# Decoder layers on one core: the router's selection moved into the projection's phase, softmax outputs transposed from PSUM, a norm one slot sooner, a first gather sooner

### What is the reference?

```python
# x, ctx: (16, 256, 256) f32, 16 heads, T = 4096 tokens
h = layernorm(x + self_attention(x))                # heads of 16
h = layernorm(h + cross_attention(h, ctx) @ Wu + bu)
logits = h @ router_w.T                             # 8 experts
top, ids = top_k(logits, 2); share = softmax(top)
h = layernorm(h + sum(share * expert[ids](h)))      # 256 -> 1024 -> gelu -> 256
g = gelu(mix(h) @ Wg.T); r, k, v = mix(h) @ Wr.T, mix(h) @ Wk.T, mix(h) @ Wv.T
y = groupnorm((r @ k) * decay_weights @ v)          # linear attention, mix: token shift
h = layernorm(h + (y * g) @ Wo.T)
h = layernorm(h + window_attention(h, ctx, ctx))    # band of 128 keys each side
out = layernorm(h + gated_experts(h))
```

### What was edited?

Four parts. "post" computes the logits of block n - 1 after the projection of block n + 1, from the transposed block that it keeps in SBUF, and selects with max and max_index; it stores the top values and their indices once, and no transposed copy. "moe" loads these two tensors in place of the transposed activations. In self and window attention ScalarE's copy of the output is gone, and VectorE transposes straight from PSUM; TensorE's next product waits for that transpose. In "rwkv" the statistics, scales and normalisation of the next block stand one slot earlier, as do the copy of its transpose and the difference of shifted rows; and the engines begin when 7 of the 18 constant loads have landed and wait for the other 11 before the second step.

```diff
 phase_core (self and window)
-                pe.wait_ge(o_copied, quad + 1)
+                if quad:
+                    pe.wait_ge(turned, quad)
...
-                dve.wait_ge(o_copied, n + 2)
-                nc.vector.transpose(o_turned[:, j % 2], o_sb[:, j % 2]).then_inc(turned, 1)
+                dve.wait_ge(pv_done, n + 3)
+                nc.vector.transpose(o_turned[:, j % 2], o_ps[:]).then_inc(turned, 1)
...
-            def copy_out(quad):
-                act.wait_ge(pv_done, quad + 3)
-                act.wait_ge(o_ready, quad + 1)
-                nc.scalar.activation(o_sb[:, quad % 2], o_ps[:], ACT.Copy).then_inc(o_copied, 1)
 phase_post
+            sp.wait_ge(top_i_done, NBLK)
+            sp.dma_start(tops, top[:].rearrange("p t e -> p (t e)")).then_inc(tops_stored, 16)
+            sp.dma_start(top_ids, top_i[:].rearrange("p t e -> p (t e)")).then_inc(tops_stored, 16)
+            sp.wait_ge(tops_stored, 32)
...
+            def logits(n):
+                pe.wait_ge(xT_out, n + 2)
+                if n:
+                    pe.wait_ge(lg_out, n)
+                for t in range(TPB):
+                    for k in range(KD):
+                        mm = nc.tensor.matmul(lg_ps[:, t * NE:(t + 1) * NE], xoT[:, n % 2, k, t * P:(t + 1) * P],
+                                              rw[:, k], start=(k == 0), stop=(k == KD - 1))
+                mm.then_inc(lg_done, 1)
+
             def body(i, s, last):
+                n = i * 2 + s
+                if not last:
                     project(i + s, 1 - s)
+                if n:
+                    logits(n - 1)
+                pe.wait_ge(normed, n + 1)
+                pe.wait_ge(xT_out, n + 1)
...
+            logits(NBLK - 1)
...
+                if n > 1:
+                    select(n - 2)
+
+            def select(b):
+                dve.wait_ge(lg_done, b + 1)
+                nc.vector.tensor_copy(scores[:, b * TPB:(b + 1) * TPB].rearrange("p t e -> p (t e)"),
+                                      lg_ps[:, 0:TPB * NE]).then_inc(lg_out, 1)
+                dve.wait_ge(lg_out, b + 1)
+                for t in range(b * TPB, (b + 1) * TPB):
+                    op = nc.vector.max(out=top[:, t], in_=scores[:, t])
+                op.then_inc(top_done, 1)
+                dve.wait_ge(top_done, b + 1)
+                for t in range(b * TPB, (b + 1) * TPB):
+                    op = nc.vector.max_index(out=top_i[:, t], in_max=top[:, t], in_values=scores[:, t])
+                op.then_inc(top_i_done, 1)
...
-                    act.dma_start(x_outT[:, tok].rearrange("(k p) n -> p k n", p=P), xoT[:, s])\
-                        .then_inc(stored[s], 16)
 phase_moe
+            sp.dma_start(top[:].rearrange("p t e -> p (t e)"), tops).then_inc(selected, 16)
+            sp.dma_start(top_i[:].rearrange("p t e -> p (t e)"), top_ids).then_inc(selected, 16)
...
-            for b in range(NBLK):
-                sp.dma_start(xt[:, :, b * BLK:(b + 1) * BLK],
-                             xT[:, b * BLK:(b + 1) * BLK].rearrange("(k p) n -> p k n", p=P))\
-                    .then_inc(x_columns[b], 16)
...
-                        mm = nc.tensor.matmul(router(b)[:, t * NE:(t + 1) * NE], xt[:, k, tile * P:(tile + 1) * P],
-                                              rw[:, k], start=(k == 0), stop=(k == KD - 1))
...
+            dve.wait_ge(selected, 32)
 phase_rwkv
-        NCONST = 16 * 18
+        NCONST = 16 * 11
+        first_consts = ph.sem("first_consts")
+        NFIRST = 16 * 7
...
+                if i == -1 and s == 0:
+                    dve.wait_ge(consts, NCONST)
...
+                if s == 3 and ok(a):
+                    statistics(a, r3, summed3, stats3, stats3_done, mv3, mv3_done)
                 if s == 4 and ok(d):
                     dve.wait_ge(groot_done, d + 1)
                     nc.vector.reciprocal(grstd[:], groot[:]).then_inc(grecip_done, 1)
-                if s == 4 and ok(a):
-                    statistics(a, r3, summed3, stats3, stats3_done, mv3, mv3_done)
...
-                if s == 5 and ok(a):
+                if s == 4 and ok(a):
                     if a >= 4:
                         act.wait_ge(summed4, a - 3)
                     normalise(a, r3, rstd3, shift3, shift3_done, x3[:, a % 4], x3_done)
...
-                if s == 6 and ok(a):
+                if s == 5 and ok(a):
                     for k in range(KD):
                         act.wait_ge(work_done, unit["at", a, k] + 1)
...
+                if s == 3 and ok(a):
+                    scales(a, mv3, mv3_done, rstd3, pow3, shift3, shift3_done)
...
-                if s == 4 and ok(a):
-                    scales(a, mv3, mv3_done, rstd3, pow3, shift3, shift3_done)
...
-                if s == 6 and ok(a):
+                if s == 5 and ok(a):
                     for k in range(KD):
                         pool.wait_ge(work_free[bank("at", a, k)], uses("at", a, k))
                     nc.gpsimd.tensor_tensor(dx[:].rearrange("p k b n -> p (k b) n"),
```

More of the change, by code:

```diff
@@ L31 @@
 MOE_TILES = 2 * T // P + NE - 1
-ROUTE_STEPS = 47
+ROUTE_STEPS = 30
 LN_EPS = 1e-5
@@ L284, in phase_core @@
         probs = ph.sb("probs", [P, 2, 4, 2, S])
-        o_sb = ph.sb("o_sb", [P, 2, S])
         o_turned = ph.sb("o_turned", [P, 2, S])
@@ L307, in phase_core @@
         pv_done = ph.sem("pv_done")
-        o_copied = ph.sem("o_copied")
         turned = ph.sem("turned")
@@ L452, in _ @@
             filling.then_inc(filled, 1)
-            dve.sem_inc(o_copied, 1)
             def maximum(n, p):
@@ L561, in body @@
                         copy_rows(m + 1)
-                    if p % 2 == 0 and m:
-                        copy_out(m // 2 - 1)
                     for h2 in range(2):
@@ L573, in _, with phase_post @@
                 body(n)
-            copy_out(B * QUADS - 1)
-def phase_post(nc, name, o_T, groups, w_out, bias, x_in, ident, x_out, x_outT, routes=None):
+def phase_post(nc, name, o_T, groups, w_out, bias, x_in, ident, x_out, router=None):
     with Phase(nc, name) as ph:
@@ L597, in phase_post @@
         NT = T // P
[L598 to L607, removed]
+        router_T, tops, top_ids = router
+        rw = ph.sb("rw", [P, KD, NE])
+        scores = ph.sb("scores", [P, NT, NE])
+        top = ph.sb("top", [P, NT, NE])
+        top_i = ph.sb("top_i", [P, NT, NE], U32)
+        lg_ps = ph.ps("lg_ps", [P, BLK])
+        lg_done = ph.sem("lg_done")
+        lg_out = ph.sem("lg_out")
+        top_done = ph.sem("top_done")
+        top_i_done = ph.sem("top_i_done")
+        tops_stored = ph.sem("tops_stored")
         turned = groups and w_out is None
@@ L628, in phase_post @@
         n_in = 2 if groups else 1
-        n_out = 2 if x_outT is not None else 1
+        n_out = 1
         NCONST = 16 * (1 + (0 if not groups or turned else 1) + (TPB if bias is not None else 0)
-                       + (2 if routes else 0))
+                       + 1)
         @block.sync
@@ L650, in _ @@
                     sp.dma_start(bias_sb[:, t], bias.partition_broadcast(P)).then_inc(consts, 16)
-            if routes:
-                sp.dma_start(pos[:].rearrange("p r t -> p (r t)"), positions).then_inc(consts, 16)
-                sp.dma_start(share[:].rearrange("p r t -> p (r t)"), shares).then_inc(consts, 16)
+            sp.dma_start(rw[:], router_T.rearrange("(k p) e -> p k e", p=P)).then_inc(consts, 16)
             load_all(sp, load)
@@ L678, in project @@
                 mm.then_inc(y_done, 1)
+            def logits(n):
[7 more added lines that the diff above has]
+                mm.then_inc(lg_done, 1)
             def body(i, s, last):
-                if groups and not last:
+                n = i * 2 + s
+                if not last:
                     project(i + s, 1 - s)
[L683 to L693, removed]
+                if n:
+                    logits(n - 1)
+                pe.wait_ge(normed, n + 1)
+                pe.wait_ge(xT_out, n + 1)
+                for t in range(TPB):
+                    for k in range(KD):
+                        mm = nc.tensor.transpose(xT_ps[:, k, t * P:(t + 1) * P],
+                                                 xo[:, s, t, k * P:(k + 1) * P], idt[:])
+                mm.then_inc(xT_done, 1)
+            project(0, 0)
+            for n in range(NBLK):
+                body(n // 2, n % 2, n == NBLK - 1)
+            logits(NBLK - 1)
         @block.gpsimd
@@ L698, in _ @@
             nc.gpsimd.memset(power[:], -0.5).then_inc(power_set, 1)
-            if bias is not None or routes:
+            if bias is not None:
                 pool.wait_ge(consts, NCONST)
[L702 to L715, removed]
             def body(i, s, last):
-                if routes and not last:
-                    gather(i + s, 1 - s)
                 if bias is not None:
@@ L748, in body @@
                         nc.vector.tensor_tensor(r[:, s], y_ps[:, s], res[:, s], ALU.add).then_inc(summed, 1)
```

(89 more changed lines are left out.)

### What does the profiler show before the change?

The page is one execution under the profiler, slowest core; times in us unless marked ns, Lnnn a source line. Parts: engine busy times, 40 slices in busy tenths (PEclk is TensorE's granted clock), DMA queues, the critical chain, the costliest instruction groups (busy, mean ns, idle before and its releaser), DMA issues. The chain is left out here.

```text
span 3173.4 us, 52785 instructions
## 1 busy us (share of the span) xinstructions
PE 2705.2 (85%) x19330; PEld 2003.7 (63%) x19330; DVE 1520.5 (48%) x2919; ACT 1233.7 (39%) x3004; POOL 978.2 (31%) x1436
## 2 busy tenths in 40 slices
PE   8688849999999998785999999458788489996998
PEld 4355537777777776675999999435555367763454
DVE  3577725555455554235000000156786466664666
ACT  2388835554555544001222222133343267771110
POOL 5333314434444443122111111255553323330000
PEclk9899979999999999895999999779998699997999
DMA  6865321111111111655555555357666365522110
GB/s 206 171 124 119 83 91 49 46 54 45 56 49 50 54 45 40 220 196 183 182 183 183 182 183 181 89 117 142 157 151 133 71 128 114 115 49 69 59 41 20
DMA packets 258392, 351.63 MB, mean 111 GB/s; under 512 B 32633, under 2 KB 208769, under 8 KB 248929
## 3 DMA queue, kind: packets, MB, share of 16 engines
q1 hardware_dynamic: 245264, 322.24, 37.9%
q0 software_dynamic: 6480, 17.70, 1.9%
q10 hardware_dynamic: 6400, 8.39, 0.7%
HBM read 250.77 MB, written 97.45 MB: 110 GB/s over the span
## 5 line engine op out<-in xcount | busy, mean ns | idle before, releaser
L1224 POOL TENSOR_TENSOR cross_probs<-cross_probs,cross_rsum 128x1024 f32<-128x1024 f32 x128 | 242.5, 1895 | 470.2 <-DVE cross_rsum L1173 470.2
L2114 PEld LDWEIGHTS moe_hT_ps<-moe_xgT,moe_w 128*128 128x128 f32 x2272 | 267.4, 194 | 5.5 <-issue 2.0
L2114 PE MATMUL moe_hT_ps<-moe_xgT,moe_w 128*128 128x128 f32 x2272 | 267.9, 277 | 1.4 <-ACT moe_xgT L2159 1.4
L2294 DVE COPY moe_y<-moe_y_ps 128x256 f32<-128x256 f32 x71 | 30.1, 425 | 494.0 <-PE moe_y_ps L2125 494.0
L2125 PE MATMUL moe_y_ps<-moe_w,moe_hT 128*128 x1136 | 257.0, 379 | 0.6 <-DVE moe_y L2294 0.6
L2167 ACT ACTIVATE moe_hT<-moe_hT_ps 128x512 f32<-128x512 f32 x142 | 84.9, 598 | 406.7 <-PE moe_hT_ps L2114 406.7
L1096 ACT ACTIVATE cross_probs<-cross_s_ps,cross_nmax 128x256 f32<-128x256 f32 x512 | 235.9, 475 | 3.9 <-DVE cross_nmax L1167 3.9
L2445 PE MATMUL ffn_y_ps<-ffn_w,ffn_xt 128*128 128x512 f32 x512 | 230.1, 599 | 5.3 <-DVE ffn_acc L2595 5.3
L2125 PEld LDWEIGHTS moe_y_ps<-moe_w,moe_hT 128*128 128x128 f32 x1136 | 210.3, 190 | 26.7 <-issue 1.0
L458 DVE TENSOR_REDUCE window_nmax<-window_s_ps 128x4 f32<-128x1024 f32 x128 | 156.7, 1224 | 92.7 <-PE window_s_ps L380 92.6
L2193 POOL DMA_INDIRECT moe_xg<-scratch_x,moe_source x71 | 67.5, 951 | 429.8 <-PE moe_xT_ps L2103 427.5
(11 more groups left out here) (284 smaller groups left out, 5773.0 us busy)
## 6 DMA issues: line engine op xcount, KB each, us to landing
moe_w<-in_w_T SPq DMA_DIRECT2D x79, 1024.0 KB, 5.0
scratch_cross_T<-cross_o_sb SPq DMA_DIRECT2D x128, 128.0 KB, 1.8
post_o<-scratch_cross_T SPq DMA_DIRECT2D x8, 2048.0 KB, 10.2
scratch_qk_parts<-qkv_parts SPq DMA_DIRECT2D x64, 192.0 KB, 2.3
scratch_rwkv_parts<-rwkv_parts SPq DMA_DIRECT2D x64, 192.0 KB, 3.3
scratch_y_sorted<-moe_y SPq DMA_DIRECT2D x71, 128.0 KB, 1.7
self_q<-scratch_qk_parts SPq DMA_DIRECT2D x16, 384.0 KB, 5.2
self_k<-scratch_qk_parts SPq DMA_DIRECT2D x16, 384.0 KB, 7.0
```

The source lines that it names most:

```text
L1224: nc.gpsimd.tensor_tensor(probs[:, p % 2], probs[:, p % 2], rsum[:, p % 2].unsqueeze(2).broadcast_to([P, 4, S]), ALU.mult)\
L2114: mm = nc.tensor.matmul(hT_ps[:, j % 2, c, f * P:(f + 1) * P], w1[:, j % W1_BUFS, k, (4 * c + f) * P:(4 * c + f + 1) * P], xgT[:, j % 2, k ...
```

### How fast was the old version?

| what | before |
|---|---|
| median of 3 runs | 3176.33 us (3173.05 to 3176.93) |
| profiled execution, its span | 3175.18 us, 3173.4 us |
| PE / DVE / ACT / POOL busy | 2705.2 / 1520.5 / 1233.7 / 978.2 us |
| granted TensorE clock, 1310 to 1424 us ("post") | 0.95, PE busy 99.91 of 114 us |
| granted TensorE clock, 1424 to 1456 us (router) | 0.50, PE busy 27.45 of 32 us |
| 137 to 412 us (self attention) | PE 234.25, ACT 229.42, DVE 199.77 us busy of 275 |
| 2180 to 2460 us (linear phase) | PE 229.00, DVE 203.21, POOL 146.26 us busy of 280 |

### Faster or slower?

The edit saved 1.0% of the run time.

| what | before | after |
|---|---|---|
| median of 5 runs | 3175.45 us (3173.05 to 3176.93) | 3142.74 us (3135.89 to 3145.32) |
| profiled execution, its span | 3175.18 us, 3173.4 us | 3135.89 us, 3134.2 us |
| PE / DVE / ACT / POOL busy, us | 2705.2 / 1520.5 / 1233.7 / 978.2 | 2683.9 / 1524.8 / 1187.9 / 975.9 |

The ratio is 0.9895, with a 95% interval of 0.9884 to 0.9906: 32.7 us faster by medians. The profiled execution is the fastest of the five, 39.2 us shorter in span than the one before.

A forecast was written before the change was run, and what follows sets the result against it. The prediction took a serial stretch between the second projection and the expert phase to bound the kernel there. Router 14, norm 14, gather 6 and copy 3 sum to 37 us off 3176.33: 3139 us, range 3118 to 3157.

The forecast's parts named there:

- the reason for the norm's gain: Linear phase: TensorE's 13.2 us wait in five blocks for the normalised tile goes, and the gated-tile wait shortens.
- The router: Between second projection and expert phase: about 31 us leave the path, 14 and 3 come back in the projection, net 14 saved.
- 14 us for the logits: Projection's phase: the 128 router matmuls reappear at 0.95 clock, half of 27.4 us, some 14 us coming back.
- 3 for the tail: End of the projection's phase: the last block's logits, selection and two stores add about 3 us.
- The first gather: Linear phase's start: gather sat 11.0 us behind the constants; waiting for seven, not eighteen, saves about 6 us.
- ScalarE's copy of the softmax output from PSUM: Both softmax phases: the copy runs while TensorE makes the next transposed scores; removing it saves 3 us for 128 quads.
- the prediction's ceiling of 0.1 us a quad: Softmax phases: taking out ScalarE's 0.39 us copy gives at most 0.1 us a quad.
- The norm a slot sooner: Linear phase: earlier norm removes the normalised-tile wait and the gated-tile wait shortens; counted 2 us a block, 14 in all.
- the difference of shifted rows leaves GpSimd's queue ahead of the gating: Linear phase, GpSimd: this shortens TensorE's wait for the gated tile, 16.5 us in six blocks.
- The way to a slower kernel: Longer linear-phase slots (3 us in each of 8 blocks) and half-clock projection logits (27 us for 14): about 3190 us; slower 0.02.

### Why was the prediction right, and where a step of it was wrong?

The time was right: 3139 us was forecast, with 3118 to 3157, and 3142.74 measured. One step, the reason for the norm's gain, was wrong. The main cause of the gain is in two parts of about one size. The router's stage left the expert phase's start and came back smaller in the projection's: with the router alone put back the kernel took 3157.0 us for 3142.7, 14 us. The linear phase got shorter, by 20.7 us in the profiled executions: 7 us by medians for the sooner gather (3149.9 us with it alone put back) and 10 for the earlier norm (3152.4 us). With ScalarE's copy put back the kernel was 1.6 us faster, within its spread; the four parts, each put back alone, sum to 29.5 of the 32.7 us.

- The router, 31 us off the expert phase's start and 17 back in the projection's phase, net 14: the net was right, and the 31 too (34.3 us from the expert phase's start to the routing arithmetic became 2.7). What came back was 18.1, but with other terms. I counted 14 us for the logits and 3 for the tail. From the first projection matmul to the last the phase grew by 9.3 us, as five blocks' logits run there at 1.85 us each. The tail grew by 7.3, because the last three blocks' logits follow the last projection: 1.85 us for the sixth block's, 3.5 and 3.6 us at half clock for the last two's, and then the selection and the stores. The first matmul came 1.5 us later, behind the router's weights. So of the two terms the logits inside the projection were too large (9.3 us for 14) and the tail too small (7.3 for 3), the delayed start was not counted, and that the sum is right within some 1 us is partly luck.
- The first gather, 6 us from waiting for seven constants in place of eighteen: right. It starts 6.1 us into the linear phase instead of 12.3. With all constants waited for again the kernel took 7.2 us more by medians, with intervals that overlap a little; the shorter start is also seen in the traces, 182.8 us from the phase's start to the first normalised output with the sooner gather alone, for 189.4 before.
- ScalarE's copy of the softmax output from PSUM, 3 us for 128 quads: right within what can be told. The 3 was a choice, as the prediction's ceiling of 0.1 us a quad would allow 12.8. The two phases became 0.7 and 1.7 us shorter, and with the copy alone put back the kernel took 3141.2 us for 3142.7. ScalarE was busy 229 of 275 us in self attention, but the chain of a quad goes exponentials, values, transposed scores, and the copy ran beside the last of these. The Trainium skill's page "VectorE: DVE Perf Modes", section on the TRN2 errata, gives VectorE a fixed cost of 120 cycles for a source in PSUM and 58 for one in SBUF; by that, an estimate from the page, a transpose from PSUM would take 65 ns more. The trace shows 440 for 434 ns, so it does not bear this out, and the measurement decides.
- The norm a slot sooner, 14 us of waits of TensorE removed: its size met the profiled executions (5.9 us while the pipeline fills and 8.0 in its steady part) and not the medians (9.7 us), and its mechanism was wrong in two steps, so that the size was luck. First, I said that the difference of shifted rows leaves GpSimd's queue ahead of the gating and shortens that wait. It does not: in GpSimd's order the difference still stands behind the split of the output and ahead of the gating, only its slot's number changed. TensorE came to the gated tile sooner and waited longer for it, 20.4 us for 16.5 in the stretch of six blocks. Second, I took the removed wait for the gain. The wait for the normalised tile did fall from 13.2 to 0.2 us, but 9.8 of it came back as longer waits for the gated tile, the attention weights and the remainder. Over the seven steady blocks TensorE was idle for 64.6 us before and 63.8 after, and busy for 236.9 and 229.5 us with the same matmuls. What shortened the steady part was the granted clock, 0.92 over these blocks for 0.89 (0.96 for 0.93 in 200 us of them). With two useless matmuls a block put into the wait for the gated tile, the old slots took 3139.1 us and the new ones 3134.4: 4.7 us apart instead of 9.7 (intervals as wide as this difference leave it open how much of it is left), and the steady part was no longer with the old slots (288.7 us) than with the new (290.8). The slot's own worth, as far as these runs show it, is the 5 us by which the pipeline fills sooner (177.1 us for 182.3 with the extra matmuls in both, 176.9 for 182.8 without).
- The way to a slower kernel, 3190 us, by VectorE's statistics ahead of the attention weights and by logits at half clock: TensorE does wait longer for the attention weights, but little, 5.5 us in 17 waits for 1.8 in 7, and only two of eight blocks' logits ran at half clock.

What stays open is why one and the same wait lets the clock fall in one execution and not in another. The waits themselves can be named. In the changed kernel's profile the clock falls once in each of the first four steady blocks, behind the wait for the gated tile (3.9 us at the longest). With the later gather put back, and the same slots, it falls there and a second time, behind a wait of 1.86 us for the blended tile, which in the changed kernel's profile is as long and costs no clock. That the earlier slot itself raised the clock is therefore not shown: with these slots and no extra matmuls four profiles have 0.96, 0.96, 0.94 and 0.91 in 200 us, with the old ones two have 0.93. There is one profile of each kernel, so that the steady stretch of the changed kernel's slower runs was not seen. The mean clock of the whole span was measured in each of them, and it goes with the time: 0.940 at 3135.9 us, 0.939 at 3136.6, 0.937 at 3142.7 and 0.936 at 3145.3. That the difference lies in the linear phase is argued, not shown.

### What carries over to other kernels?

A stage that all engines wait for is worth moving into a phase whose bound engine absorbs it, but count the phase's tail by itself: here the last two blocks' share stood there alone, at the lower clock. Where a wait is removed from a phase with several waits a block, see in the view of waits how much of it stands again elsewhere, and compare the busiest engine's idle and busy time and its granted clock over the same work before crediting the removed wait. Read the order of each engine's queue, not the numbers of the slots, before saying that a piece leaves the path.

### What did the runs show of the hardware that was not expected?

Adding work to the busiest engine made the kernel faster: two matmuls of 0.97 us a block, inside a wait of the linear phase, took the kernel with the norm in its old slots from 3152.4 to 3139.1 us (12.1 us less by the ratios to the kernel before), as the granted clock of the steady stretch rose from 0.93 to 0.96. In that stretch TensorE was busy 167 us of 200 without them and 176 with them, and the time at 1.2 GHz went from some 14 to 8 us in 100, an estimate from the two means. The Trainium skill's page "TensorE: Matmul & The Clock Gate", section "What's actually happening", says that the gate sets the clock by how busy the engine has been recently; the trace agrees. Its section "HAM oscillation — how this bites in real kernels" tells of a kernel whose recurring waits throttle it again in every pass of its loop; here the clock is seen at its lower level behind waits of 1.9 and 3.9 us in a block, and not behind every such wait.

The same code in the linear phase ran with a steady clock of 0.96 in one execution and 0.91 in another, with phases 10 us apart once the later gather is taken off. It is the likely source of the changed kernel's spread of 9.4 us: its slower runs have the lower mean clock. With the filled wait the spread was 4.7 us, but with the router alone put back and nothing filled it was 3.6, so that the spreads of four or five runs show little by themselves.
